# GpSimd in VectorE's place for one mask of a table look-up (blocks 4 to 10)

**Profiler page.** The page is one execution under the profiler, slowest core; times in us unless marked ns, Lnnn a source line. Parts: engine busy times, 40 slices in busy tenths (PEclk is TensorE's granted clock), DMA queues, the critical chain, the costliest instruction groups (busy, mean ns, idle before and its releaser), DMA issues.

```text
span 882.4 us, 13669 instructions
## 1 busy us (share of the span) xinstructions
PE 851.5 (96%) x5384; PEld 714.3 (81%) x5384; DVE 668.4 (76%) x825; ACT 377.4 (43%) x829; POOL 8.7 (1%) x14
## 2 busy tenths in 40 slices
PE   7899999999999999989999999999999999997997
PEld 7899999989878788877878888888888445886996
DVE  6798897898898998799998885534553777877764
ACT  6776877668742222122221212222221112776562
POOL 1000000000000000000000000000001000000000
PEclk9999999999999999999999999999999999998999
DMA  7101201211534101010010101002736533621000
GB/s 278 43 26 67 62 30 43 67 43 36 198 96 178 36 0 36 1 36 18 18 36 1 55 0 61 1 0 105 294 115 239 198 145 143 285 97 48 1 0 24
DMA packets 26162, 69.79 MB, mean 79 GB/s; under 512 B 3200, under 2 KB 11776, under 8 KB 24064
## 3 DMA queue, kind: packets, MB, share of 16 engines
q1 hardware_dynamic: 25632, 67.53, 21.2%
q0 software_dynamic: 480, 1.57, 0.5%
HBM read 55.98 MB, written 13.11 MB: 78 GB/s over the span
## 4 chain that ended last, share of the span: by engine, by line
PE 72%; DVE 14%; ACT 6%; DMA 4%; issue 2%; SPq 1%; POOL 0%; DVEq 0%; ACTq 0%
PE PS L837 22%; PE PS L894 10%; PE PS L1033 6%; PE PS L1141 6%; PE PS L974 4%; PE PS L674 4%; PE PS L736 4%; ACT prob L1233 4%; PE PS L1153 2%; PE PS L1078 2%; PE PS L785 2%; DMA h_dram<-h_tile 1%; PE PS L750 1%; DVE spare L1549 1%; PE PS L775 1%
## 5 line engine op out<-in xcount | busy, mean ns | idle before, releaser
L837 PE MATMUL PS<-ys,wtabA 128*128 (+1 forms) x576 | 137.1, 394 | 3.8 <-DVE hf L1752 3.3
L837 PEld LDWEIGHTS PS<-ys,wtabA 128*128 128x128 f32 x576 | 108.7, 190 | 28.1 <-issue 4.7
L1309 ACT ACTIVATE sg<-PS 128x512 f32<-128x512 f32 x42 | 25.1, 598 | 185.1 <-PE PS L837 185.1
L837 PE MATMUL PS<-ys,wtabB 128*128 (+1 forms) x384 | 89.7, 389 | 0.0
L837 PEld LDWEIGHTS PS<-ys,wtabB 128*128 128x128 f32 x384 | 72.1, 188 | 15.0
L674 PE MATMUL PS<-xs,w_sb 128*128 128x256 f32 x672 | 82.3, 284 | 0.1
L674 PEld LDWEIGHTS PS<-xs,w_sb 128*128 128x128 f32 x672 | 80.9, 192 | 1.4 <-issue 1.4
L1233 ACT ACTIVATE prob<-prob,negmax 128x64 f32<-128x64 f32 x256 | 62.9, 337 | 9.0 <-DVE negmax L1693 9.0
L894 PE MATMUL PS<-hs,wtabA 128*128 128x512 f32 x272 | 66.5, 389 | 0.0
L1752 DVE TENSOR_TENSOR hf<-sg,PS 128x512 f32<-128x512 f32 x42 | 29.2, 696 | 42.4 <-PE PS L837 22.3
L894 PEld LDWEIGHTS PS<-hs,wtabA 128*128 128x128 f32 x272 | 51.1, 188 | 10.6
(11 more groups left out here) (229 smaller groups left out, 1445.9 us busy)
## 6 DMA issues: line engine op xcount, KB each, us to landing
idx_raw<-in_idx SPq DMA_DIRECT2D x22, 384.0 KB, 3.1
y_dram<-yc SPq DMA_DIRECT2D x8, 512.0 KB, 3.8
y_raw<-y_dram SPq DMA_DIRECT2D x4, 1024.0 KB, 9.2
h_dram<-h_tile SPq DMA_DIRECT2D x16, 256.0 KB, 2.0
out_rows<-out_tile SPq DMA_DIRECT2D x16, 256.0 KB, 2.1
wo_sb<-in_wo SPq DMA_DIRECT2D x1, 4096.0 KB, 13.3
wg_sb<-in_wgate SPq DMA_DIRECT2D x2, 2048.0 KB, 9.1
wu_sb<-in_wup SPq DMA_DIRECT2D x4, 1024.0 KB, 8.1
```

The costliest lines, as they stand in the source:

```text
L837: mm = nc.tensor.matmul(PS[:, 4 + 2 * (f % 2) + q, :], w[a][:, q * D + k * P:q * D + (k + 1) * P], ys[b][:, k, bass.ds(c * CF, CF)], start ...
```

**Old kernel.**

- measured, median of 3 (lowest to highest): 887.41 us (883.5 to 890.85)
- the profiled execution: its own time, its span: 884.23 us, 882.4 us
- TensorE, VectorE, ScalarE, GpSimd busy: 851.5, 668.4, 377.4, 8.7 us
- mask of the top bit on VectorE: 11 of 949 to 960 ns
- bit 0, 1 or 2 on VectorE: 33 of 535 to 678 ns
- the stretch from 420 to 450 us: TensorE, VectorE busy: 29.47, 29.65 of 30 us

**Reference program.**

```python
def _ghost_linear(x, idx, lut):
    w = lut[idx]
    return jnp.einsum('bsh,oh->bso', x, w)
gate = _ghost_linear(x, gate_idx, lut)      # gate_idx, up_idx: 1376 x 512
up = _ghost_linear(x, up_idx, lut)
h = jax.nn.silu(gate) * up
return _ghost_linear(h, down_idx, lut)      # down_idx: 512 x 1376
```

**Patch.** For blocks 4 to 10 the mask is made on GpSimd, once both halves of the codes are converted and the last unit of the block before is done (its bit 2 shares the mask's memory). VectorE's third unit waits for it. Since VectorE's sequence now has 18 counted operations for these blocks, the counts that others wait for are worked out by a function.

```diff
+        top_bit = sem("top_bit")
...
+        POOL_BLOCKS = GROUPS[1][0] + 1
+        def units_done(blk, ops):
+            late = max(0, blk - POOL_BLOCKS)
+            return TREE * blk - late + ops - (1 if blk >= POOL_BLOCKS and ops else 0)
...
         @block.gpsimd
...
+            for blk in range(POOL_BLOCKS, NBLK):
+                pool.wait_ge(idx_conv, 2 * blk + 2)
+                pool.wait_ge(lut_seq, units_done(blk, 0))
+                nc.gpsimd.tensor_scalar(bit3[:, :], codes[:, :], 8.0, -1.0, ALU.is_ge, ALU.mult).then_inc(top_bit, 1)
...
             def convert(h):
...
-                    act.wait_ge(lut_seq, TREE * (blk - 1) + CODES_READ)
+                    act.wait_ge(lut_seq, units_done(blk - 1, CODES_READ))
...
             def table_high(blk):
-                act.wait_ge(lut_seq, TREE * (blk + 1))
+                act.wait_ge(lut_seq, units_done(blk, TREE))
...
             def lut_unit(blk, v):
                 def after(ops):
-                    dve.wait_ge(lut_seq, TREE * blk + ops)
+                    dve.wait_ge(lut_seq, units_done(blk, ops))
...
+                if v == 0 and blk >= POOL_BLOCKS:
+                    dve.wait_ge(idx_conv, 2 * blk + 2)
+                    return
                 if v == 0:
                     dve.wait_ge(idx_conv, 2 * blk + 2)
                     if blk:
                         after(0)
                     ins = nc.vector.tensor_scalar(bit3[:, :], codes[:, :], 8.0, -1.0, ALU.is_ge, ALU.mult)
...
+                    if blk >= POOL_BLOCKS:
+                        dve.wait_ge(top_bit, blk - POOL_BLOCKS + 1)
                     after(1)
                     ins = entry(t0, 0)
```

**Effect.** The kernel now needs 2.3% more time.

The changed kernel takes 905.75 us (median of 6 runs, 902.98 to 906.63), the kernel before 883.55 us beside it: a ratio of 1.0233, with a 95% interval of 1.0213 to 1.0253. The profiled execution has a span of 901.2 us, 18.8 us more than before.

The account below looks back on a forecast made before the run. TensorE (851.5 us busy) was taken to set the pace, its 7.1 us of waits for hf bounding any gain. Taking turns adds 1.6 us a block, about +5 at three; forecast 891 us, range 885 to 898.

Parts of the forecast that it names:

- the size of GpSimd's instruction: GpSimd's mask of 1536 columns at each moved block: 1.3 to 3.4 us by columns, say 2.3.
- The forecast's sum for a block without slack: Blocks 4, 7 and 8, engines taking turns: 2.3 + 0.2 of hand-over - 0.87 = +1.6 us each, about +5 for three.
- The slower case that the forecast also named: A mask of 3.4 us in turns, +2.7 us at three blocks, and a spill at a fourth: 898 us.
- the two engines take turns: GpSimd waits for the table's low part, then holds up bit 0 or follows it; 7 in 10, side by side 3 in 10.
- The wait of the table's third unit: VectorE's third unit needs GpSimd's mask, wanted about 388.0 us; run side by side, the mask ends near 388.4.
- where it costs: Masks of blocks 4, 7 and 8 lie in VectorE runs without a gap that end in a TensorE wait for hf.
- the other four have slack: Of the seven masks moved from VectorE, the four outside blocks 4, 7 and 8 have slack.

**Why the prediction was wrong.**

**The main cause.** GpSimd's mask of 128 x 1536 takes 5.38 us, where VectorE's takes 0.95 us, and VectorE can hardly work while it runs. In the timeline after the change VectorE's next instruction, the mask of bit 0, took 5.73 us instead of 0.55: it was let in only 0.14 us ahead of the end of GpSimd's. With VectorE making every mask as before and GpSimd making those seven a second time for nobody, the kernel still took 911.79 us, 3.0% more than the kernel before. VectorE is the engine that TensorE waits for at blocks 4, 7 and 8, so the time is TensorE's: it waited 17.2 us for the product in place of 7.1, and 19.6 us more in all with its other waits and a longer busy time.

**The step that failed: the size of GpSimd's instruction.** The forecast put it at 1.3 to 3.4 us, say 2.3, by columns from a fill (1.79 us for 2048 columns) and a select (0.28 us for 128). A fill and a copy do no arithmetic: 1.38 and 1.46 us for 1536 columns. A comparison alone took 4.09 us and the comparison with a multiplication 5.38 us, the latter the same for 16 to 32 bits, 16 to 16 bits and f32 to f32. The Trainium skill (GPSIMD Engine Reference, Engine selection) calls one-input work "roughly line-rate": the copy agrees with that at 1.46 us (0.95 ns a column), the mask at 5.38 us does not, and the measurement decides. The forecast's sum for a block without slack was GpSimd's time, plus 0.2 us of hand-over, less the 0.87 us that leave VectorE. With the measured size it gives 5.38 + 0.2 - 0.87 = +4.7 us at each of three blocks, 14 us in place of the 5 that were forecast. The slower case that the forecast also named (3.4 us in turns and a spill at a fourth block, 898 us) has the shape of what happened; its instruction was 2 us too short. TensorE's waits grew by less than +4.7 us a block, 4.2 us at block 4, 4.3 at block 7 and 2.4 at block 8, together 10.9; that the loss at these blocks still comes near 14 us is in part chance, because a lower clock, which is no term of the sum, added some 3.8 us there. A smaller instruction bears the size out, though not as the same kernel: with GpSimd's part cut to 768 columns, 2.78 us, and VectorE making the other half, the kernel took 1.0082 times the time before; on 883.55 us that is 890.8 us, where 891 was forecast. TensorE's waits at blocks 4, 7 and 8 grew there by 1.2 to 1.5 us, where +1.6 was forecast, but for the most part through the wait for the result.

**Right: the two engines take turns.** This was given 7 chances in 10. GpSimd started at 393.70 us beside the table's low part (393.53, 1.75 us) and took 6.82 us, 1.44 more than alone; then bit 0 was held behind it. The Trainium skill (SBUF — State Buffer, Who interferes with whom) says that an instruction of VectorE with two SBUF inputs, as the low part has, and a GpSimd instruction that reads SBUF shut each other out; those 1.44 us agree. The wait of the table's third unit, the first to read the mask, was named as well and is there: with GpSimd making half of the columns, VectorE stood idle for 1.17 us for it. With the full mask the shut-out alone was enough, as the mask made for nobody shows. That the wait for the result alone would have cost about as much is argued and not shown: the mask ended at 400.52 us and the third unit began at 400.85.

**Right: where it costs.** Blocks 4, 7 and 8 were named as those without slack. With the change at the other four blocks alone the kernel took 1.0061 times the time before, against 1.0233 with all seven: by the difference, about three quarters of the loss lie at those three. Block 8 had some slack after all, as its waits grew by 2.4 us where those of the other two grew by over 4.

**Wrong in part: the other four have slack.** They cost 0.6%, about 5 us. At two of them (5 and 9) GpSimd started ahead of VectorE and held the low part of the product, 3.90 and 4.55 us in place of 0.68, and the down product on TensorE waits for that. The forecast had looked only for what the table's units would delay.

**Left out: the clock.** TensorE's granted clock fell to its lower level for a time after the waits of 6.49 us at block 4, 6.64 us at block 7 and 2.07 us at block 8. At block 7, 24 matmuls took 7.17 us in place of 5.72. At block 8, 12 matmuls took 4.60 us in place of 2.88. Block 4 had such a fall before the change too, after a wait of 2.31 us (7.27 us, and 7.92 after), while block 7 had none then after one of 2.33 us; so the length of the wait ahead doesn't tell it alone. The three places make 3.8 of the 5.1 us by which TensorE's busy time rose.

**Open:** no run has a GpSimd instruction of the full length that leaves VectorE alone, so the wait for the result without the shut-out was not measured at that length.

**What to carry to other kernels.**

Ahead of moving an elementwise operation to GpSimd, find its time for that very operation: a fill or a copy there says nothing of a comparison, with or without a multiplication (a copy took 1.46 us here, these 4.09 and 5.38). Unless a trace shows that the two run side by side, count it at its full length against VectorE even when the result is needed late or never, and look at every VectorE instruction that can fall beside it, not only those that read its result. Where they shut each other out as here, an operation that costs VectorE 0.9 us is worth moving only where VectorE has nothing to do for as long as the other engine takes.

**What the runs showed of the hardware.**

- GpSimd's time for one input of 1536 columns: copy 1.46 us, comparison 4.09 us, comparison and multiplication 5.38 us. The last took the same from 16 to 32 bits, from 16 to 16 bits and from f32 to f32.
- VectorE isn't always shut out for the whole of GpSimd's instruction. Beside a mask of 1536 columns an instruction with two SBUF inputs, the low part of the product, was held at block 9 from 472.45 and ended at 477.00; less its own 0.68 us it was let in at about 476.32, some 1.45 us before GpSimd's end (472.39 + 5.38 = 477.77). At block 5, where it began 0.72 us into GpSimd's, the same works out to 1.44 us. Beside 768 columns the same instruction, begun 0.71 us into GpSimd's, wasn't held at all: 0.68 us. Behind the table's low part, VectorE's half mask was held for about 0.6 us beside 768 columns, and bit 0 ran unhindered while GpSimd went on for another 1.1 us (428.16 to 429.23). The Trainium skill (SBUF — State Buffer, SBUF: two separate sides) has the engine that starts first hold the pair of SBUF ports that the two share for its whole instruction: bit 0 beside 1536 columns agrees (held until 400.4 of 400.52), the others do not. What parts them was not tried; the number of GpSimd's columns is one difference.
- GpSimd's instruction is itself held: 6.82 us in place of 5.38 when the table's low part was already running.
